# Pairwise sums of scan products by accumulating DMA, in three of four quarters of a two-layer kernel

### What does this kernel compute?

```python
def step(state, inp):                # over 256 positions; d, u: [B, 256], b, c: [B, 16]
    d, b, c, u = inp
    dA = jnp.exp(d[..., None] * A)   # state: [B, 256, 16]
    state = state * dA + (d * u)[..., None] * b[:, None, :]
    y = jnp.einsum('bdn,bn->bd', state, c)
    return (state, y)
...
y = y + D[None, :, None] * u
y = y * silu(z)
```

### What does the change do?

In quarters 1, 2 and 3, for the first 14 of the 16 states, GpSimd still multiplies every state into the ring; after the odd state of a pair it issues one DMA that adds the even state's slot to the odd one's (`accum_op=ADD`, 128 x 1024 f32). TensorE sums only the odd state's slot, after the DMA has landed, and the last two states singly: nine sums for each `j` in place of sixteen. The first quarter sums all sixteen as before. The ring has four slots; the fourth lies on the memory of `low_high`, which is first used behind the last gate. An even slot is written again once the DMA has landed, the odd one once `Y` has read it. Sums are issued three states later in place of two. The list of steps is written anew, with the same steps in other places.

```diff
-LEAD, LAG = 2, 2
-RBC, RU, RH, RC = 3, 2, 2, 3
+LEAD, LAG = 2, 3
+RBC, RU, RH, RC = 3, 2, 2, 4
...
+PAIR_END = 14
...
-def paired(ph, j):
-
-
-    return False
...
+def paired(s):
...
     ph, n = divmod(s, DS)
...
+    return ph in (1, 2, 3,) and n < PAIR_END
+
+
+def sums(s):
+
+    return sum(not paired(q) or q % 2 for q in range(s + 1))
+
+
+def pairs(s):
+
+    return sum(paired(q) and q % 2 for q in range(s + 1))
...
+        with nc.sbuf_tensor("hC_last", [P, NJ, HT], F32) as hC_last:
+            pass
         low_high = sb("low_high", [P, 2 * H + 2 * HT], F32R)
...
-        hC = sb("hC", [P, NJ, RC, HT])
+        hC = sb("hC", [P, NJ, RC - 1, HT])
+        hC_of = [hC[:, :, n, :] for n in range(RC - 1)]
+        hC_of.append(hC_last[:, :, :])
...
+        def pair_landed(s):
+
+            return pair_ready[(pairs(s) - 1) % 2], 16 * ((pairs(s) + 1) // 2)
...
             def sum_state(s, j):
                 ph, n = divmod(s, DS)
-                if paired(ph, j):
+                if paired(s):
                     if n % 2 == 0:
                         return
-                    pe.wait_ge(pair_ready[j], pairs(s, j))
+                    pe.wait_ge(*pair_landed(s))
                 else:
                     pe.wait_ge(hc_ready, 2 * s + j + 1)
...
-                nc.tensor.matmul(Y[j][:, :], id_sb[:, :], hC[:, j, s % RC, :],
+                nc.tensor.matmul(Y[j][:, :], id_sb[:, :], hC_of[s % RC][:, j, :],
                                  start=False, stop=(n == DS - 1)).then_inc(y_done[j], 1)
...
-                if s >= RC:
-                    pool.wait_ge(y_done[j], sums(s - RC, j))
-                    if paired((s - RC) // DS, j) and (s - RC) % 2 == 0:
-                        pool.wait_ge(pair_ready[j], pairs(s - RC + 1, j))
-                nc.gpsimd.tensor_tensor(hC[:, j, s % RC, :], hs[:, s % RH, j, :], Cs[:, s % RBC, :],
+                if s >= RC and paired(s - RC) and (s - RC) % 2 == 0:
+                    pool.wait_ge(*pair_landed(s - RC + 1))
+                elif s >= RC:
+                    pool.wait_ge(y_done[j], sums(s - RC))
+                nc.gpsimd.tensor_tensor(hC_of[s % RC][:, j, :], hs[:, s % RH, j, :], Cs[:, s % RBC, :],
                                         ALU.mult).then_inc(hc_ready, 1)
...
+                if j == 1 and paired(s) and n % 2:
+                    pool.wait_ge(hc_ready, 2 * s + 2)
+                    nc.gpsimd.dma_start(hC_of[s % RC], hC_of[(s - 1) % RC], accum_op=ALU.add).then_inc(pair_ready[(pairs(s) - 1) % 2], 16)
```

More of the change, by code:

```diff
@@ L70, in first_tile @@
     return [0, 0, T0, 2 * T0, 2 * T0 + T1][k]
-def paired(ph, j):
-    return False
-def sums(s, j):
+def paired(s):
     ph, n = divmod(s, DS)
[L82 to L89, removed]
+    return ph in (1, 2, 3,) and n < PAIR_END
[3 more added lines that the diff above has]
+    return sum(paired(q) and q % 2 for q in range(s + 1))
 def conv_halves(ph):
@@ L129 @@
 ORDER = """
[L130 to L174, removed]
+i0.0 i0.1 c0.0 c0.1 i1.0 i1.1 z0.0 z0.1 p0.0 z0.2 z0.3 c1.0 c1.1 p0.1 p0.2 lead0 i2.0 s0.0 p1.0 s0.1 s1.0 p1.1
+   s1.1 s2.0 p1.2 s2.1 s3.0 s3.1 s4.0 s4.1 s5.0 s5.1 c2.0 s6.0 i2.1 s6.1 s7.0 s7.1 c2.1 s8.0 i3.0 s8.1 s9.0 s9.1
+   c3.0 s10.0 i3.1 s10.1 s11.0 s11.1 s12.0 s12.1 c3.1 s13.0 s13.1 s14.0 s14.1 s15.0 s15.1 gate0.0 gate0.1
+   gate0.2 gate0.3 lead1 s16.0 x1.0 s16.1 x1.1 s17.0 s17.1 x1.2 s18.0 x1.3
@@ new lines @@
+up1.0 tanh1.0 mul1.0 x1.4 s18.1 s19.0 s19.1 cb1.0 z1.0 z1.1
+up1.1 tanh1.1 mul1.1 cb1.1
+up1.2 s20.0 tanh1.2 s20.1 s21.0 s21.1 z1.2 down1.0 down1.1 mul1.2 cb1.2
+up1.3 unpack0 down1.2 s22.0 tanh1.3 s22.1 s23.0 mul1.3 cb1.3
+up1.4 s23.1 tanh1.4 s24.0 mul1.4 cb1.4 s24.1 s25.0 p2.0 s25.1
+up1.5 tanh1.5 s26.0 s26.1 p2.1 mul1.5 down1.3 down1.4 cb1.5 deq0
+up1.6 tanh1.6 s27.0 s27.1 mul1.6 unpack1 cb1.6
+up1.7 tanh1.7 s28.0 s28.1 s29.0 mul1.7 cb1.7 down1.5 p2.2
+up1.8 tanh1.8 s29.1 s30.0 mul1.8 cb1.8 z1.3 down1.6 down1.7 deq1
@@ new lines @@
+up1.9 tanh1.9 s30.1 mul1.9 down1.8 cb1.9 s31.0 s31.1 gate1.0
+up1.10 lead2 s32.0 s32.1 down1.9 tanh1.10 gate1.1 s33.0 mul1.10 s33.1 cb1.10 gate1.2
+up1.11 gate1.3 tanh1.11 mul1.11 x2.0 down1.10 down1.11 unpack2 s34.0 s34.1 s35.0 x2.1 s35.1
+up1.12 tanh1.12 s36.0 s36.1 x2.2 s37.0 mul1.12 s37.1 x2.3
+up2.0 tanh2.0 x2.4 mul2.0 cb2.0 down1.12 s38.0 post1.0 s38.1 s39.0 s39.1 post1.1
+up2.1 tanh2.1 mul2.1 cb2.1
+up2.2 tanh2.2 z2.0 down2.0 down2.1 deq2 mul2.2 cb2.2
+up2.3 tanh2.3 s40.0 unpack4 s40.1 mul2.3 cb2.3
@@ new lines @@
+up2.4 tanh2.4 mul2.4 z2.1 p3.0 cb2.4 down2.2 p3.1 down2.3 deq4 s41.0 s41.1
+up2.5 tanh2.5 s42.0 s42.1 mul2.5 cb2.5
+up2.6 tanh2.6 s43.0 down2.4 mul2.6 cb2.6 p3.2 down2.5 unpack3 deq3
+up2.7 tanh2.7 s43.1 mul2.7 cb2.7
+up2.8 down2.6 z2.2 s44.0 s44.1 s45.0 tanh2.8 s45.1 s46.0 mul2.8 cb2.8 s46.1 s47.0 s47.1
+up2.9 tanh2.9 mul2.9 z2.3 lead3 gate2.0 down2.7 s48.0 cb2.9 s48.1
+up2.10 s49.0 tanh2.10 gate2.1 mul2.10 s49.1 down2.8 gate2.2 cb2.10 gate2.3
+up2.11 tanh2.11 s50.0 mul2.11 x3.0 split26 down2.9 s50.1 s51.0 s51.1 x3.1 down2.10
@@ new lines @@
+up2.12 tanh2.12 down2.11 s52.0 s52.1 mul2.12 split27 unpack8
+up3.0 down2.12 s53.0 s53.1 tanh3.0 s54.0 deq8 mul3.0 post2.0 post2.1 split28
+up3.1 tanh3.1 unpack5 s54.1 down3.0 mul3.1 deq5 split29
+up3.2 tanh3.2 down3.1 s55.0 mul3.2 split30 down3.2 unpack9 s55.1
+up3.3 deq9 tanh3.3 mul3.3 split31
+up3.4 tanh3.4 s56.0 unpack6 s56.1 mul3.4 down3.3 split32
+up3.5 z3.0 tanh3.5 z3.1 mul3.5 down3.4 deq6 down3.5 z3.2 split33
+up3.6 tanh3.6 s57.0 s57.1 unpack10 mul3.6 split34 s58.0
+up3.7 tanh3.7 down3.6 deq10 mul3.7 split35
@@ L175 @@
+up3.8 tanh3.8 z3.3 unpack7 s58.1 s59.0 mul3.8 down3.7 deq7 split36
+up3.9 down3.8 tanh3.9 s59.1 s60.0 s60.1 mul3.9 split37
+up3.10 tanh3.10 unpack11 s61.0 down3.9 mul3.10 deq11 split38
+up3.11 down3.10 tanh3.11 s61.1 s62.0 s62.1 mul3.11 split39 s63.0 s63.1
+up3.12 tanh3.12 down3.11 mul3.12 split40 gate3.0 gate3.1
+up3.13 tanh3.13 mul3.13 gate3.2 split41
+up3.14 tanh3.14 down3.12 mul3.14 down3.13 down3.14 gate3.3 x4.0 split42 x4.1
 up3.15 tanh3.15 mul3.15 split43
 up4.0 tanh4.0 mul4.0 down3.15 post3.0 post3.1 split44 dsplit4.0
-up4.1 tanh4.1 down4.0 mul4.1 split45 dsplit4.1
@@ L178 @@
-up4.2 tanh4.2 down4.1 mul4.2 split46 dsplit4.2
-up4.3 down4.2 tanh4.3 mul4.3 split47 dsplit4.3
-up4.4 tanh4.4 mul4.4 down4.3 split48 dsplit4.4
+up4.1 tanh4.1 mul4.1 down4.0 split45 dsplit4.1
+up4.2 tanh4.2 mul4.2 down4.1 split46 dsplit4.2
+up4.3 tanh4.3 mul4.3 split47 dsplit4.3 down4.2
+up4.4 down4.3 tanh4.4 mul4.4 split48 dsplit4.4
 up4.5 tanh4.5 mul4.5 down4.4 split49 dsplit4.5
-up4.6 tanh4.6 mul4.6 split50 down4.5 dsplit4.6
-up4.7 down4.6 tanh4.7 mul4.7 split51 dsplit4.7
-up4.8 tanh4.8 mul4.8 split52 down4.7 dsplit4.8
@@ L185 @@
[L185 to L191, removed]
+up4.6 tanh4.6 mul4.6 down4.5 split50 dsplit4.6
+up4.7 tanh4.7 down4.6 mul4.7 split51 dsplit4.7
+up4.8 down4.7 tanh4.8 mul4.8 split52 dsplit4.8
@@ L192 @@
+up4.9 tanh4.9 mul4.9 split53 down4.8 dsplit4.9
+up4.10 tanh4.10 mul4.10 split54 down4.9 dsplit4.10
+up4.11 tanh4.11 down4.10 mul4.11 split55 dsplit4.11
+up4.12 tanh4.12 mul4.12 split56 dsplit4.12 down4.11
+up4.13 tanh4.13 down4.12 mul4.13 split57 dsplit4.13
+up4.14 tanh4.14 mul4.14 down4.13 dsplit4.14
+up4.15 down4.14 down4.15 tanh4.15 mul4.15 dsplit4.15 post4.0 post4.1
 """
@@ L225, in in_order @@
     assert at["inp", PH - 1, 1] < at["cb", 1, 0]
+    assert at["gate", PH - 1, 1] < at["dsplit", PH, 0]
     assert at["scan", 2 * DS, 1] < at["pre", 3, 1]
@@ L552, in sum_state @@
                 ph, n = divmod(s, DS)
-                if paired(ph, j):
+                if paired(s):
                     if n % 2 == 0:
                         return
-                    pe.wait_ge(pair_ready[j], pairs(s, j))
+                    pe.wait_ge(*pair_landed(s))
                 else:
                     pe.wait_ge(hc_ready, 2 * s + j + 1)
-                first = n == paired(ph, j)
-                if first:
+                if n == paired(s):
                     if ph:
@@ L803, in pre @@
                         for j in range(NJ):
-                            act.wait_ge(y_done[j], sums(2 * DS, j))
+                            act.wait_ge(y_done[j], sums(2 * DS))
                     for hk in range(2):
@@ L1048, in gate @@
                     for j in range(NJ):
-                        dve.wait_ge(y_done[j], sums((ph + 1) * DS - 1, j))
+                        dve.wait_ge(y_done[j], sums((ph + 1) * DS - 1))
                         nc.vector.tensor_tensor(gt[:, j, :, :], Y[j][:, :].rearrange("p (b l) -> p b l", b=HB), zs[:, :, j, :],
```

### What did one profiled run look like?

The page is one execution under the profiler, slowest core; times in us unless marked ns, Lnnn a source line. Parts: engine busy times, 40 slices in busy tenths (PEclk is TensorE's granted clock), DMA queues, the critical chain, the costliest instruction groups (busy, mean ns, idle before and its releaser), DMA issues. The chain is left out here.

```text
span 514.3 us, 4913 instructions
## 1 busy us (share of the span) xinstructions
PE 471.9 (92%) x1360; PEld 248.6 (48%) x1360; DVE 399.4 (78%) x503; ACT 274.6 (53%) x435; POOL 308.9 (60%) x267
## 2 busy tenths in 40 slices
PE   4897995299999998999999998999999999999995
PEld 2332441154444443444444444355665566788883
DVE  2499999779998989988889998887898953444442
ACT  3883984244335623533272374368898734555541
POOL 0149998548885766735656875744687662455540
PEclk9979999759999999989999999899999999999998
DMA  7246865214472544215454522232243100100001
GB/s 215 78 166 238 239 216 182 73 61 136 153 187 78 155 113 145 73 54 157 148 150 117 171 84 80 83 95 90 86 149 116 61 0 0 41 1 1 0 0 42
DMA packets 34299, 54.43 MB, mean 106 GB/s; under 512 B 5528, under 2 KB 11336, under 8 KB 34272
## 3 DMA queue, kind: packets, MB, share of 16 engines
q1 hardware_dynamic: 34272, 54.12, 33.7%
HBM read 52.75 MB, written 1.34 MB: 105 GB/s over the span
## 5 line engine op out<-in xcount | busy, mean ns | idle before, releaser
L905 POOL TENSOR_TENSOR hC<-hs,Cs 128x512 f32<-128x512 f32 x128 | 197.7, 1559 | 77.2 <-DVE hs L1025 38.3
L1025 DVE TENSOR_TENSOR_SCAN hs<-dA,dBu 128x512 f32<-128x512 f32 x128 | 151.6, 1213 | 6.0
L755 ACT ACTIVATE dA<-delta,nA 128x510 f32<-128x510 f32 x128 | 87.0, 687 | 96.2 <-DVE hs L1025 95.8
L566 PE MATMUL Y<-hC,id_sb 128*128 128x512 f32 x256 | 123.1, 608 | 8.5 <-POOL hC L905 8.4
L644 PE MATMUL PB<-early,w_sb 128*128 128x512 f32 (+1 forms) x208 | 98.2, 617 | 3.5 <-DVE xT L1069 1.9
L648 PE MATMUL PB<-xT,wr 128*128 128x512 f32 x384 | 98.5, 405 | 2.2 <-DVE xT L1069 1.0
L1018 DVE TENSOR_TENSOR dBu<-du,Bs 128x1024 f32<-128x1024 f32 x64 | 91.8, 1435 | 1.8 <-DMA Bs<-rows 1.6
L648 PEld LDWEIGHTS PB<-xT,wr 128*128 128x128 f32 x384 | 71.5, 188 | 24.7 <-issue 7.3
L566 PEld LDWEIGHTS Y<-hC,id_sb 128*128 128x128 f32 x256 | 48.1, 193 | 72.0 <-issue 49.1
L678 PE MATMUL DN<-act_t,w_sb 128*128 128x512 f32 (+1 forms) x168 | 78.2, 595 | 1.0 <-issue 1.0
L644 PEld LDWEIGHTS PB<-early,w_sb 128*128 128x128 f32 (+1 forms) x208 | 39.5, 192 | 56.6 <-issue 51.6
(11 more groups left out here) (116 smaller groups left out, 425.5 us busy)
## 6 DMA issues: line engine op xcount, KB each, us to landing
Bs<-rows SPq DMA_DIRECT2D x64, 256.0 KB, 3.8
Cs<-rows SPq DMA_DIRECT2D x64, 256.0 KB, 3.9
cbs<-rows SPq DMA_DIRECT2D x8, 256.0 KB, 3.5
w_sb<-in_w1T SPq DMA_DIRECT2D x4, 396.0 KB, 6.0
w_sb<-in_w3T SPq DMA_DIRECT2D x4, 396.0 KB, 4.3
w_sb<-in_w2T SPq DMA_DIRECT2D x6, 256.0 KB, 3.8
x_sb<-in_x SPq DMA_DIRECT2D x1, 1024.0 KB, 8.3
pk<-in_pkG SPq DMA_DIRECT2D x4, 256.0 KB, 2.7
```

The source lines that it names most:

```text
L566: nc.tensor.matmul(Y[j][:, :], id_sb[:, :], hC[:, j, s % RC, :], start=False, stop=(n == DS - 1)).then_inc(y_done[j], 1)
L755: nc.scalar.activation(dA[j][:, :].rearrange("p (b l) -> p b l", b=HB)[:, :, 1:L], delta[:, ph % 2, j, :].rearrange("p (b l) -> p b l", b= ...
L905: nc.gpsimd.tensor_tensor(hC[:, j, s % RC, :], hs[:, s % RH, j, :], Cs[:, s % RBC, :], ALU.mult).then_inc(hc_ready, 1)
L1025: nc.vector.tensor_tensor_scan(hs[:, s % RH, j, :], dA[j][:, :], dBu[:, s % RU, j, :], 0.0, ALU.mult, ALU.add).then_inc(h_ready, 1)
```

### How fast was the old version?

| what | value |
|---|---|
| time, median of 3 runs | 516.16 us (515.08 to 516.26) |
| the profiled execution: its time, its span | 516.05 us, 514.3 us |
| busy: TensorE, VectorE, GpSimd, ScalarE | 471.9, 399.4, 308.9, 274.6 us |
| sums into Y (L566), 256 records | 123.1 us |
| product with C on GpSimd (L905), 128 | 197.7 us, 1559 ns each |
| dBu on VectorE (L1018), 64 | 91.8 us, 1435 ns each |
| scan on VectorE (L1025), 128 | 151.6 us, 1213 ns each |

### Did it help?

Change in run time: +5.8%.

The kernel became slower: 544.51 us (median of 4 runs, 542.47 to 545.27) against 515.62 us, a ratio of 1.0576 (95% interval 1.0540 to 1.0613), some 29 us. The forecast was 498 us. The profiled execution has a span of 541.9 us.

What follows compares the result with a forecast made beforehand. TensorE, busy 290.2 of 300 us, was taken as the bound; with 36.1 us of sums gone, VectorE (266.5 us) plus some 16 us of waits gives 282 us, 18 us less: 516 - 18 = 498 us, range 484 to 511 us.

Steps and rivals of the forecast that it cites:

- 42 sums fewer take 36.1 us off TensorE: In three quarters, seven pairs each, one state's two sums (1.72 us) go for every pair: 21 x 1.72 = 36.1 us.
- That is worth 18 us: From 100 to 400 us, TensorE drops to about 254 us, VectorE limits at 266.5 us; the stretch takes 282 us.
- some 16 us of waits: Waits between engines in the 100 to 400 us stretch, put on top of VectorE's 266.5 us to give 282 us.
- GpSimd, busy 198.6 of 300 us, has room for the issues: From 100 to 400 us, GpSimd issues 21 transfers; no record of that engine prices one, but it has room.
- A pair lands in 6 to 9 us and mostly in time: Each pair's transfer lands in an estimated 6 to 9 us; the ring gives two states of time, two times 3.9 us.
- The way to the other side: Transfers of some 16 us stall the ring 3 us per pair, 63 us; about 530 us; slower had chance 0.09.

### Why was the prediction wrong?

The main cause of the slower time: the 21 accumulating transfers that GpSimd issues cost 24.7 us (544.5 us with them, 519.8 us with the same nine sums and no transfers), nearly all of it in VectorE's operations beside GpSimd's, which take longer, while the work that the transfers take from TensorE gave back nothing (518.6 us with sixteen sums in the same list). Nearly all the rest, some 4 us, goes with the new list, the longer ring and the longer lag together (518.6 against 514.5 us).

- *42 sums fewer take 36.1 us off TensorE.* Right: its sums in the three quarters fell from 91.1 to 53.7 us, by 37.4.
- *That is worth 18 us, since TensorE, busy 290 of 300 us, is the limit and VectorE at 266.5 us the next, with some 16 us of waits.* This step failed first. With nine sums and no transfers the three quarters took 330.4 us against 332.1 us with sixteen, and VectorE's idle time was 44 us in both. The 16 us of waits had no ground: VectorE was idle 33.5 of the 300 us before, and taking work from TensorE shortened none of that. TensorE was idle 46.0 us in place of 21.1, 12.3 us of it waiting for an input from VectorE (2.5 us with sixteen sums), and the granted clock over the run was 0.944 in place of 0.962. A cut of VectorE's work showed the two limits side by side: 35 us less gave 9.1 us with sixteen sums and 17.5 us with nine, and only then were the seven sums in a quarter worth something, 7.2 us.
- *GpSimd, busy 198.6 of 300 us, has room for the issues.* This step failed too, and it set the sign: the transfers were given no price on GpSimd, nor on VectorE through it. The issues are 25.7 us of busy time on an engine that is busy 60% of the span. With them the three quarters took 25.1 us more than with the same sums and no transfers (355.5 against 330.4 us), and 22.8 us of that is VectorE's operations taking longer (busy 308.8 against 286.0 us). Seven dBu's of 2.9 to 5.2 us stand behind transfers, 18.5 us above their median; without transfers none took over 2.32 us.
- *How the 24.7 us divide.* With dBu formed from one input in SBUF in place of two, none took over 1.225 us, and the transfers cost 11.5 us. So some 13 us come with dBu being held off. The other 11.5 us come without it; memsets of 0.96 us in the places of the issues, 20.1 us of GpSimd's time in all, cost 9 to 10 us, so GpSimd's own time can account for most of them. That it does so in the change itself is argued, not shown.
- *A pair lands in 6 to 9 us and mostly in time.* Near enough: 5.5 or 6.1 us at the median, 8.7 us at most, and mostly in time. TensorE's waits for a landing are 0.8 us ahead of a matmul and 1.7 us ahead of a weight load. The same bytes as plain copies issued by SyncE cost 2.3 us.
- *The way to the other side: transfers that take 16 us stall the ring, VectorE waits for GpSimd through the state buffer, about 530 us.* The side came true, the way did not. No wait of GpSimd for the landing of a pair stands in the profile, and the one wait that VectorE's scans show is 1.9 us, for ScalarE's decays. Its sum does not give its time either: 516 - 36 + 63 is 543, not 530, and that this lies close to the 544.5 us measured is luck.

In the three quarters the loss is 28.6 us: 37.4 us of sums gone, 23.5 us more of TensorE's other busy time, at a granted clock of 0.91 in place of 0.96, and 42.5 us more of TensorE idle. The first quarter and the tail did not change.

The Trainium skill, on the page "SBUF — State Buffer", section "SBUF: two separate sides", says that a VectorE operation with two SBUF inputs and a GpSimd operation that reads SBUF exclude each other for the whole instruction. The traces agree for single operations: dBu with both inputs in SBUF has a median of 1.45 us against 1.21 us with one of them in PSUM, and a maximum of 2.3 us, about its own time behind one product of GpSimd, where no transfer is issued by GpSimd. Behind a transfer dBu waited for two to four operations of GpSimd in a row.

What stays open: by which way the issue makes GpSimd's next operations follow without a gap for dBu. The records show them overlapping by some 0.45 us, and spans on GpSimd are rough; a pause on GpSimd behind the issue was not tried, nor was an operation that reads SBUF in the issue's place. What the adding costs apart from who issues it was not separated, as the copies issued by SyncE did not add. How the 20 us of memsets become 9 to 10 us of time was not followed wait by wait.

### What carries over to other kernels?

A busy share near 100% names a candidate for the limit, not its price: where a second engine is busy 89% with waits of its own, test what the freed work is worth, by leaving it out, before paying for it elsewhere. Work moved to a transfer that GpSimd issues was paid here on GpSimd, and on a VectorE operation that reads two SBUF operands beside it. Before such a move, look at which VectorE operations run beside GpSimd's with both inputs in SBUF, at who waits for GpSimd's results, and at whether a plain copy issued by SyncE would do.

### What did the runs show of the hardware that was not expected?

- A 512 KB transfer issued by GpSimd takes 1.2 us of its time, and each GpSimd operation queued directly behind it is recorded as beginning some 0.45 us before the end of the one ahead (1.70 us long in place of 1.27). A dBu then took up to 5.17 us, and ended 1.1 us after the last operation of that run.
- A memset of 128 x 1024 on GpSimd in the same place, 0.96 us, left dBu's maximum at 2.31 us.
- An accumulating 512 KB transfer within SBUF landed in 5.5 or 6.1 us (medians of two groups), a plain one issued by SyncE in 4.4 or 5.7 us.
- With less work and more gaps TensorE's granted clock fell from 0.966 to 0.926 of full speed over the run, and in the first quarter with pairs from 0.92 to 0.85; the records of its other work in the three quarters covered 250.3 us in place of 233.2.
